# The first layer's keys cut into single matmuls between its other products, the second head's maximum ahead of g's low part, and other banks for the last pair of heads

## The chip, the cores and the metric

The kernel runs on all 8 cores of one Trainium2 chip. Each core computes its own 128 query rows of the output and exchanges nothing with the others; cores 2b and 2b+1 share the context of batch b. The metric is device time in microseconds of the slowest core. The runs of the kernel before took 213.71 and 212.91 us (median 213.31 us).

## The reference

All arithmetic is float32. The input is x (4 x 256 query rows of 256 columns) and a context `ctx_2048` of 512 rows of 256 columns per batch.

```
L0:  q = x wq', k = c wk', v = c wv'   (one head of 256)
     x = x + alpha * (softmax(q k' / 16) v) wo'
L1, twice (layers "0" and "1" of the code):
     h = layer_norm(x)
     qh = h wq + bq,  kh = [c wk + bk ; bias_k],  vh = [c wv + bv ; bias_v]    (16 heads of 128)
     x = x + concat_h( softmax(qh kh' / sqrt(128)) vh ) wo + bo
     h = layer_norm(x);  x = x + gelu(h w_fc1 + b_fc1) w_fc2 + b_fc2
```

## The kernel before, in words

**Numbers in two parts.** Each float32 operand of a product is held as a high part (HI, rounded to the fp32r type that TensorE takes) and a low part (LO, the rest). ACT writes HI as a copy, and then DVE (or GpSimd, for weights) subtracts it from the source to get LO. A product of two such operands is three matmuls: HI by LO, HI by HI, LO by HI. So each operand that one product hands to the next costs a copy on ACT, a subtraction on DVE and two semaphores.

**Engines.** The order of the work is written out by hand, one program for each engine; there is no scheduler. PE is TensorE. ACT makes high parts (`..._hi`), and the exponentials of the softmax (`exps`). DVE makes low parts (`..._lo`), the row maxima (`maximum`, L751), minus the scaled maximum (`shift_of`, L760), the sums and the scaling of the probabilities (`sums`, L771 to L776). GpSimd (POOL) makes low parts of weights (`split_lo`, L378, pieces of 128x256), the rows' reciprocal root of the layer norm (`ln_rstd`) and the bias products. SP issues all loads, in one queue.

**Pairs of heads.** Block 0 of the weights is L0; blocks 1 to 8 and 9 to 16 are the pairs of heads of the two layers, `n` in the code; a block has a half 0 (key and query weights, "kq") and a half 1 (value and output weights, "vo"). In the first five pairs of a layer the keys are computed: `keys(l, k)`, k from 0 to 9, is one head's keys for all 512 context rows, six matmuls of 512 columns into one PSUM bank, then HI (`keys_hi`) and LO (`keys_lo`) into `kS`. In the last three pairs they are not: `q_times_k` multiplies the queries by the key weights (`g_ps`, one head at a time through the same columns), and `g_parts_hi` and `g_parts_lo` (L737, L739) turn that into parts.

**Banks.** `KEY_BANKS` says into which of six banks each head's keys go: S0 and S1 are the two banks of `scores_ps`, G `g_ps`, Q `q_bank`, C `cmix_ps`, X `x_ps`. Before it writes a bank, `keys` waits until the low part of the last key head in that bank is made (`k_lo`).

**The start** (up to some 40 us). L0 runs: scores, `output_weights`, transposes, `first_mix`, `first_out`, layer norm (`ln_transposes`). Keys 0 to 4 of layer 0 lie whole between these. Then for pair 1: `queries(1)`, keys 5, `query_transposes(1)`, keys 6, `scores(1)`, `queries(2)`, keys 7, `query_transposes(2)`, keys 8 and 9, then `scores(2)` and `transposes(1)`, the transposes of the probabilities. DVE makes the low parts of the key weights of blocks 1 to 4 (`first_keys_parts_lo`, L860), GpSimd those of their query weights.

**The steps.** Then for each layer a loop over a = 0 to 8, n = n0 + a. PE issues in a step: scores(n+1), transposes(n), head_outputs(n-1), `q_times_k(n+2, 0)`, mix_context(n) (24 matmuls, with `q_times_k(n+2, 1)` between its halves in a = 3 and 4 and behind it in a = 5), attention_out(n-1) (`pT_ps<-w_vo_parts,mixS`). `q_times_k(n+2, 1)` waits until the low part of the first head's g is made, since both heads use `g_ps`. The last pair (16) has its own forms: `last_transposes` spreads the probabilities over four places in three banks, and `last_mix` writes its two halves into two banks.

Lines of the profile: L1026 is any product, L1052 query transposes, L1089 and L1090 `q_times_k`, L1132 transposes of probabilities, L1145 and L1181 the last pair's, L472 a block's high part, L481 `queries_hi`, L492 `keys_hi`, L746 `keys_lo`, L722 `query_rows`, L731 `queries_lo`, L776 the scaling of the probabilities.

## Time and profile before

| what | value |
|---|---|
| runs of the kernel before | 213.71 and 212.91 us, median 213.31 us |
| profiled execution | 212.79 us; span of its slowest core (3) 211.1 us |
| spans of the cores | 210.2 to 211.1 us |
| granted TensorE clock, mean of a core | 0.998 to 1.000 |
| PE busy | 202.4 us, 96% of the span |
| DVE, ACT, POOL busy | 166.8, 142.7, 129.9 us |

The profiled execution's time is 1.7 us longer than its span: that lies before the first and behind the last instruction. PE's matmuls are pipelined: a row's length has some 0.25 us of filling at its end in which the next row has already begun, so PE's own pace is read from one row's start to the next row's start.

### The profile page before, as it was taken

The page shows a single profiled execution, that of the slowest core. Times are in us where ns is not written, and L with a number is a line of the kernel's source. Part 1 is how long each engine was busy: PE and PEld are TensorE (multiplying, and loading weights), DVE is VectorE, ACT ScalarE, POOL GpSimd, SP SyncE. Part 2 cuts the span into 40 slices and gives each one's busy share as a digit, 9 for nine tenths or more (in the row PEclk, how much of TensorE's full clock was granted, in tenths as well). Part 3 has the DMA queues.
Part 4 walks back from the last instruction along what each step waited for, and adds up shares of the span by engine and source line. Part 5 has one row for each costly group of instructions (what it writes and reads, how often), then busy time and mean ns, then how long its engine had stood idle before and what let it go on. Part 6 is the DMA issues. An engine that isn't in the chain of part 4 may idle for free.

```text
span 211.1 us, 5498 instructions; the slowest of 8 cores (210.2 to 211.1 us)
## 1 busy us (share of the span) xinstructions
PE 202.4 (96%) x1370; PEld 181.7 (86%) x1370; DVE 166.8 (79%) x404; ACT 142.7 (68%) x313; POOL 129.9 (62%) x199
## 2 busy tenths in 40 slices
PE   6889899999999999999999999999999999999994
PEld 5668678889899898979898789999999998989884
DVE  1389888889999888888946688999998887985442
ACT  3477387778787767788946465987876767665440
POOL 1028557769988776739891532699896665729200
PEclk9999999999999999999999999999999999999999
DMA  5993779684566553444300068338523062300000
GB/s 76 302 332 92 222 214 330 208 223 118 159 193 158 163 181 107 144 124 117 113 0 3 15 165 257 118 99 201 197 29 102 2 118 84 101 3 0 0 3 25
DMA packets 11756, 26.91 MB, mean 127 GB/s; under 512 B 1456, under 2 KB 6336, under 8 KB 11728
## 3 DMA queue, kind: packets, MB, share of 16 engines
q1 hardware_dynamic: 11728, 26.57, 43.3%
q8 instruction: 13, 0.21, 0.4%
q14 instruction: 15, 0.12, 0.2%
HBM read 26.42 MB, written 0.15 MB: 126 GB/s over the span
## 4 chain that ended last, share of the span: by engine, by line
PE 82%; DVE 4%; ACT 4%; DMA 4%; issue 3%; SPq 1%; POOL 0%; DVEq 0%; ACTq 0%; POOLq 0%
PE scores_ps L1026 18%; PE cmix_ps L1169 18%; PE q_bank L1026 7%; PE pT_ps L1132 6%; PE pT_ps L1026 6%; PE x_ps L1192 6%; PE g_ps L1026 4%; DMA cT_raw<-cT 4%; PE cmix_ps L1026 2%; PE x_ps L1026 2%; PE q_bank L1052 2%; PE pT_ps L1152 1%; PE q_bank L1270 1%; PE pT_ps L1398 1%; ACT cT_raw L499 1%
## 5 line engine op out<-in xcount | busy, mean ns | idle before, releaser
L378 POOL TENSOR_TENSOR w_vo_parts<-raw_vo,w_vo_parts 128x256 fp32r<-128x256 f32 x72 | 50.9, 739 | 11.0 <-ACT w_vo_parts L472 11.0
L378 POOL TENSOR_TENSOR w_kq_parts<-raw_kq,w_kq_parts 128x256 fp32r<-128x256 f32 x64 | 46.9, 764 | 16.0 <-ACT w_kq_parts L472 16.0
L1169 PE MATMUL cmix_ps<-probsT,c_parts 128*128 128x256 f32 x360 | 47.5, 285 | 0.0
L1169 PEld LDWEIGHTS cmix_ps<-probsT,c_parts 128*128 128x128 f32 x360 | 44.7, 191 | 0.3 <-issue 0.2
L499 ACT ACTIVATE cT_raw<-scores_ps,softmax_stats 128x512 f32<-128x512 f32 x33 | 22.7, 690 | 13.4 <-DVE softmax_stats L760 12.3
L751 DVE TENSOR_REDUCE softmax_stats<-scores_ps 128x1 f32<-128x512 f32 x33 | 22.2, 679 | 0.6 <-PE scores_ps L1026 0.5
L392 POOL TENSOR_TENSOR bias_products<-q_rows,pair_rows_sb 128x256 f32<-128x256 f32 x16 | 12.6, 790 | 15.4 <-DVE q_rows L722 15.4
L788 DVE TENSOR_TENSOR probsT<-pT_ps,probsT 128x512 fp32r<-128x512 f32 (+1 forms) x32 | 20.0, 665 | 1.1 <-ACT probsT L520 0.7
L520 ACT ACTIVATE probsT<-pT_ps 128x512 fp32r<-128x512 f32 (+1 forms) x32 | 17.1, 582 | 5.4 <-PE pT_ps L1132 5.0
L776 DVE TENSOR_SCALAR cT_raw<-cT_raw,softmax_stats 128x512 f32<-128x512 f32 x32 | 18.6, 616 | 1.9 <-DVE softmax_stats L773 0.3
L1026 PE MATMUL scores_ps<-cT_parts,gS 128*128 128x512 f32 x78 | 19.1, 393 | 0.4 <-DVE cT_parts L879 0.4
L472 ACT ACTIVATE w_vo_parts<-raw_vo 128x1024 fp32r<-128x1024 f32 x18 | 18.9, 1060 | 0.0
L399 POOL TENSOR_SCALAR c_raw<-ones,softmax_stats 128x128 f32<-128x128 f32 x32 | 15.2, 483 | 6.1 <-DVE softmax_stats L773 3.1
L472 ACT ACTIVATE w_kq_parts<-raw_kq 128x1024 fp32r<-128x1024 f32 x17 | 18.1, 1065 | 0.0
L1192 PE MATMUL x_ps<-cmS,w_vo_parts 128*128 128x256 f32 (+1 forms) x120 | 17.3, 287 | 0.0
L1132 PE MATMUL pT_ps<-ident,cT_raw 128*128 128x128 f32 x124 | 16.8, 275 | 0.5 <-ACT cT_raw L499 0.4
L1026 PEld LDWEIGHTS scores_ps<-cT_parts,gS 128*128 128x128 f32 x78 | 14.1, 188 | 3.4 <-issue 0.8
L1026 PE MATMUL scores_ps<-kS,qS 128*128 128x512 f32 x60 | 16.4, 398 | 0.0
L1132 PEld LDWEIGHTS pT_ps<-ident,cT_raw 128*128 128x128 f32 x124 | 13.9, 141 | 2.3 <-issue 1.1
L481 ACT ACTIVATE qS<-q_bank 128x256 fp32r<-128x256 f32 x17 | 6.6, 386 | 13.3 <-PE q_bank L1052 12.6
L1192 PEld LDWEIGHTS x_ps<-cmS,w_vo_parts 128*128 128x128 f32 x120 | 14.9, 190 | 0.6 <-issue 0.5
L1026 PE MATMUL pT_ps<-w_vo_parts,mixS 128*128 128x256 f32 x90 | 14.4, 295 | 0.7 <-ACT mixS L549 0.7
(197 smaller groups left out, 420.6 us busy)
## 6 DMA issues: line engine op xcount, KB each, us to landing
raw_vo<-weights SPq DMA_DIRECT2D x19, 512.0 KB, 4.9
raw_kq<-weights SPq DMA_DIRECT2D x18, 512.0 KB, 5.8
pair_rows_sb<-query_rows SPq DMA_DIRECT2D x16, 128.0 KB, 4.4
pair_rows_sb<-key_shift_rows SPq DMA_DIRECT2D x16, 128.0 KB, 5.3
raw_kq<-first_weights SPq DMA_DIRECT2D x2, 256.0 KB, 5.1
cT_raw<-cT SPq DMA_DIRECT2D x1, 512.0 KB, 7.6
c_raw<-c_rows SPq DMA_DIRECT2D x1, 512.0 KB, 10.0
pair_rows_sb<-up_bias_row SPq DMA_DIRECT2D x1, 512.0 KB, 6.1
```

The costliest lines, as they stand in the source:

```text
L378: ins = nc.gpsimd.tensor_tensor(wS[half][:, s, LO, at], raw[half][:, n % RAW_SLOTS, at], wS[half][:, s, HI, at].bitcast(F32), ALU.subtract)
L399: ins = nc.gpsimd.tensor_scalar(spread[:, h], ones[:], eb[:, n % 2, h:h + 1], rz[:, n % 2, h:h + 1], ALU.mult, ALU.mult)
L472: nc.scalar.activation(wS[half][:, n % SLOTS[half], HI], raw[half][:, n % RAW_SLOTS], ACT.Copy).then_inc(w_hi[half], 1)
L499: nc.scalar.activation(probs[:, h], scores_ps[:, h], ACT.Exp, bias=shift[:, n % 2, h:h + 1], scale=SCALE if n else SCALE0, accum_out=z[:, ...
L520: nc.scalar.activation(probsT[:, HI, chunks, heads], pT_ps[:, chunks, heads], ACT.Copy).then_inc(t_hi, 1)
L751: max_marks[n, h] = mark(nc.vector.reduce_max(mx[:, n % 2, h:h + 1], scores_ps[:, h], AX_X))
L776: nc.vector.tensor_scalar(probs[:, h], probs[:, h], rz[:, s, h:h + 1], None, ALU.mult).then_inc(probs_ready, 1)
L788: nc.vector.tensor_tensor(probsT[:, LO, chunks, heads], pT_ps[:, chunks, heads], probsT[:, HI, chunks, heads].bitcast(F32), ALU.subtract). ...
L1026: ins = nc.tensor.matmul(out, lhsT(parts[0]), rhs(parts[1]), start=(i == 0 and not begun), stop=(i == len(passes) - 1 and not open_end))
L1132: ins = nc.tensor.transpose(pT_ps[:, c, h], probs[:, h, c * P:(c + 1) * P], ident[:])
L1169: ins = nc.tensor.matmul(cmix_ps[:, j], cS[:, s, c, j * P:(j + 1) * P], probsT[:, part, c], start=(c == 0 and (part, s) == (HI, LO)), stop ...
L1192: ins = nc.tensor.matmul(*lhs, start=(i == 0 and lhs is wide), stop=(i == len(terms) - 1 and lhs is wide))
```

## The change

1. **A stream of keys.** In layer 0 `keys` can be issued in pieces: `first_layer_keys(count)` issues the next `count` of the 60 matmuls of the ten key heads, wherever a head's six begin or end. Its calls are put between the products of the start: 2, 2, 6, 8, 14, 6 (before `queries(1)`), then 4, 8, 6, 4. The six of one head now stand with both LO-weight matmuls last, and wait for the weights' low part only ahead of these. Key head 5 goes into S0 rather than X.
2. **Who makes the low part of block 3's key weights.** GpSimd instead of DVE (`third_keys_lo`), ahead of the query half of blocks 3 and 4. DVE makes that of block 4 right behind the layer norm, ahead of `query_rows(1)`; keys_lo 4 and 5 go ahead of `queries_lo(1)`.
3. **ACT and SP.** `split_hi(4, 0)` goes ahead of the layer norm's high parts; `queries_hi(2)` ahead of key head 7's high part. The load of block 4 goes ahead of the row of key shifts of pair 1.
4. **g's low part.** In the steps that form g (a = 3, 4, 5 of each layer) `maximum(n+1, 1)` and its `shift_of` go ahead of `g_parts_lo(n+2, 0)`.
5. **The last pair.** The order of the four places of the transposes and of the two banks of `last_mix` is turned; the mix of pair 15 is copied out behind the last pair's probabilities, not ahead of them; two waits move behind the work that doesn't need them.

No matmul, copy, subtraction or load is added or left out.

```diff
-KEY_BANKS = ((S1, S0, G, C, S1, X, G, C, X, G), (Q, Q, S1, G, C, S0, G, C, X, G))
+KEY_BANKS = ((S1, S0, G, C, S1, S0, G, C, X, G), (Q, Q, S1, G, C, S0, G, C, X, G))
...
-ROW_KEYS, QUERY_KEYS, LATE_KEYS, SHIFT_KEYS = ((3,), (4, 5)), ((), ()), ((4, 5), (6,)), ((6, 7), (7,))
-FIRST_PAIRS = 4
+ROW_KEYS, QUERY_KEYS, LATE_KEYS, SHIFT_KEYS = ((3,), (4, 5)), ((4, 5), ()), ((), (6,)), ((6, 7), (7,))
+FIRST_KEYS_BY_DVE, THIRD = (1, 2, 4), 3
...
-        last_pT = (pT_ps[:, 0], scores_ps[:, 1, 0:2 * QN].rearrange("p (h q) -> p h q", h=2), qT_bank, pT_ps[:, 2])
-        last_cmix = (cmix_ps[:, 0], g_ps[:, 0])
+        last_pT = (scores_ps[:, 1, 0:2 * QN].rearrange("p (h q) -> p h q", h=2), qT_bank, pT_ps[:, 0], pT_ps[:, 2])
+        last_cmix = (g_ps[:, 0], cmix_ps[:, 0])
...
+            load_query_row(1)
+            load_half(4, 0)
             load_rows(1)
-            load_half(4, 0)
...
-            for n in range(1, 4):
+            for n in range(1, THIRD):
                 split_lo(n, 0, LO_PIECES // 2)
+            split_lo(THIRD, 0, 0, LO_PIECES // 2, third_keys_lo)
+            ln_rstd(0)
...
-            ln_rstd(0)
-            split_lo(4, 0, LO_PIECES // 2)
+            for n in range(THIRD, 5):
+                split_lo(n, 0, LO_PIECES // 2)
...
+            split_hi(4, 0)
             normalized_hi(0)
-            keys_hi(0, 3)
-            split_hi(4, 0)
-            keys_hi(0, 4)
+            for k in range(3, 6):
+                keys_hi(0, k)
             split_hi(5, 0)
...
+                queries_hi(n0 + 1)
                 if l == 0:
                     keys_hi(l, 2 * KEY_PAIRS[l] - 3)
-                queries_hi(n0 + 1)
...
-                    if n == LAST:
-                        cmix_hi(n - 1)
...
-                    if a < PAIRS:
-                        probsT_hi(n) if n < LAST else last_probsT_hi()
+                    if n == LAST:
+                        last_probsT_hi()
+                        cmix_hi(n - 1)
+                    elif a < PAIRS:
+                        probsT_hi(n)
...
-            keys_lo(0, 0)
...
             first_mix_parts_lo()
-            first_keys_parts_lo(3)
+            keys_lo(0, 0)
...
-                for k in ROW_KEYS[l]:
-                    keys_lo(l, k)
+                if l == 0:
+                    first_keys_parts_lo(4)
+                else:
+                    for k in ROW_KEYS[l]:
+                        keys_lo(l, k)
                 query_rows(n0)
+                if l == 0:
+                    for k in ROW_KEYS[l]:
+                        keys_lo(l, k)
                 for k in QUERY_KEYS[l]:
                     keys_lo(l, k)
-                if l == 0:
-                    first_keys_parts_lo(4)
                 queries_lo(n0)
                 for k in LATE_KEYS[l]:
                     keys_lo(l, k)
...
-                    if 1 <= a and n - 1 < LAST:
+                    if 1 <= a and n < LAST:
...
+                        cmix_lo(n - 1)
...
-                    if a + 2 < PAIRS and not has_keys(n + 2):
-                        g_parts_lo(n + 2, 0)
+                    forms_g = a + 2 < PAIRS and not has_keys(n + 2)
                     if a < PAIRS - 2:
                         maximum(n + 1, 1)
+                    if forms_g:
+                        shift_of(n + 1, 1)
+                        g_parts_lo(n + 2, 0)
                     if n == LAST:
                         last_cmix_lo()
                     if 1 <= a:
                         mix_first(n - 1)
-                    if a < PAIRS - 2:
+                    if a < PAIRS - 2 and not forms_g:
                         shift_of(n + 1, 1)
...
-            def keys(l, k):
...
+                if begin == 0:
+                    pe.wait_ge(first_keys_hi, 1) if n == 1 else pe.wait_ge(w_hi[0], n)
+                    earlier = [j for j in range(k) if KEY_BANKS[l][j] == bank]
+                    if earlier:
+                        pe.wait_ge(k_lo, number - k + earlier[-1] + 1)
...
+                passes = [(HI, c, s) for c in range(DC) for s in (LO, HI)] + [(LO, c, HI) for c in range(DC)]
+                for at in range(begin, end):
+                    part, c, s = passes[at]
+                    if at == 2 * DC:
+                        if n == THIRD:
+                            pe.wait_ge(third_keys_lo, 1)
+                        elif n in FIRST_KEYS_BY_DVE:
+                            pe.wait_ge(first_keys_lo, FIRST_KEYS_BY_DVE.index(n) + 1)
+                        else:
+                            pe.wait_ge(w_lo[0], n)
+                    ins = nc.tensor.matmul(key_ps[bank], w_part(n, part, WK)[:, c, h * DH:(h + 1) * DH], cT[:, s, c],
+                                           start=(at == 0), stop=(at == len(passes) - 1))
+                if end == len(passes):
+                    ins.then_inc(k_done, 1)
+
+            key_matmuls = [0]
+
+            def first_layer_keys(count):
+
+                while count:
+                    k, begin = divmod(key_matmuls[0], 3 * DC)
+                    end = min(begin + count, 3 * DC)
+                    keys(0, k, begin, end)
+                    key_matmuls[0] += end - begin
+                    count -= end - begin
 
             def wait_bank_keys(l, bank):
 
@@ -1135,8 +1173,9 @@
 
             def last_transposes():
                 pe.wait_ge(t_lo, 2 * LAST)
-                pe.wait_ge(v_add_done, LAST - 1)
                 for c in range(TC):
+                    if c == TC // 2:
+                        pe.wait_ge(v_add_done, LAST - 1)
...
-                pe.wait_ge(c_lo, LAST - 1)
                 for j in range(DC):
+                    if j:
+                        pe.wait_ge(c_lo, LAST - 1)
...
+            first_layer_keys(2)
             output_weights()
+            first_layer_keys(2)
             transposes(0)
-            keys(0, 0)
+            first_layer_keys(6)
             first_mix()
-            keys(0, 1)
+            first_layer_keys(8)
             first_out()
-            for k in range(2, 4):
-                keys(0, k)
+            first_layer_keys(14)
             ln_transposes(0)
-            keys(0, 4)
+            first_layer_keys(6)
 
             for l in range(LAYERS):
                 n0 = first_pair(l)
                 queries(n0)
                 behind = 2 * KEY_PAIRS[l] - KEYS_BEHIND_LN[l]
-                keys(l, behind)
+                keys(l, behind) if l else first_layer_keys(4)
                 query_transposes(n0)
-                keys(l, behind + 1)
+                keys(l, behind + 1) if l else first_layer_keys(8)
                 scores(n0)
                 queries(n0 + 1)
-                keys(l, behind + 2)
+                keys(l, behind + 2) if l else first_layer_keys(6)
                 query_transposes(n0 + 1)
-                for k in range(behind + 3, 2 * KEY_PAIRS[l]):
-                    keys(l, k)
+                keys(l, behind + 3) if l else first_layer_keys(4)
```

PE, from `ln_transposes(0)` (rows `x_ps<-ident,xT_raw`) to the transposes of pair 1's probabilities (`pT_ps<-ident,cT_raw`); rows `...<-cT_parts,w_kq_parts` are key matmuls. Before:

```order
L1026 MATMUL q_bank<-w_kq_parts,xT_parts 128x256 x6
L1026 MATMUL x_ps<-cT_parts,w_kq_parts 128x512 x6
L1052 MATMUL q_bank<-ident,q_rows 128x128 x2
L1026 MATMUL g_ps<-cT_parts,w_kq_parts 128x512 x6
L1026 MATMUL scores_ps<-kS,qS 128x512 x6
L1026 MATMUL q_bank<-w_kq_parts,xT_parts 128x256 x6
L1026 MATMUL cmix_ps<-cT_parts,w_kq_parts 128x512 x6
L1052 MATMUL q_bank<-ident,q_rows 128x128 x2
L1026 MATMUL x_ps<-cT_parts,w_kq_parts 128x512 x6
L1026 MATMUL g_ps<-cT_parts,w_kq_parts 128x512 x6
L1026 MATMUL scores_ps<-kS,qS 128x512 x6
L1132 MATMUL pT_ps<-ident,cT_raw 128x128 x8
```

Now:

```order
L1040 MATMUL scores_ps<-kS,qS 128x512 x6
L1040 MATMUL q_bank<-w_kq_parts,xT_parts 128x256 x6
L1098 MATMUL x_ps<-cT_parts,w_kq_parts 128x512 x4
L1098 MATMUL g_ps<-cT_parts,w_kq_parts 128x512 x2
L1066 MATMUL q_bank<-ident,q_rows 128x128 x2
L1098 MATMUL g_ps<-cT_parts,w_kq_parts 128x512 x4
L1040 MATMUL scores_ps<-kS,qS 128x512 x6
L1170 MATMUL pT_ps<-ident,cT_raw 128x128 x8
```

Before, 18 key matmuls stood between scores(1) and scores(2), and the last head's six behind the second pair's query transposes; now there are 10, and the last head's first two stand ahead of those transposes.

DVE in a step that forms g (the piece is the same for a = 3, 4 and 5 of each layer), the difference from before:

```order
 TENSOR_TENSOR probsT<-pT_ps,probsT 128x512 x2
+TENSOR_REDUCE softmax_stats<-scores_ps 128x1
+TENSOR_SCALAR softmax_stats<-softmax_stats 128x1
 TENSOR_TENSOR c_raw<-g_ps,gS 128x256
 TENSOR_TENSOR gS<-g_ps,c_raw 128x2x128
-TENSOR_REDUCE softmax_stats<-scores_ps 128x1
 TENSOR_TENSOR c_raw<-x_ps,c_raw 128x256
-TENSOR_SCALAR softmax_stats<-softmax_stats 128x1
 TENSOR_TENSOR x_ps<-x_ps,c_raw 128x2x128
```

The maximum and the shift have moved up past the two instructions of g's low part.

## Rows read from the trace of the kernel before

**Rows 1.** The page: span, and busy time of the engines
```profile
span 211.1 us, 5498 instructions; the slowest of 8 cores (210.2 to 211.1 us)
PE 202.4 (96%) x1370; PEld 181.7 (86%) x1370; DVE 166.8 (79%) x404; ACT 142.7 (68%) x313; POOL 129.9 (62%) x199
```

**Rows 2.** The page: chain that ended last, by engine
```profile
PE 82%; DVE 4%; ACT 4%; DMA 4%; issue 3%; SPq 1%; POOL 0%; DVEq 0%; ACTq 0%; POOLq 0%
```

**Rows 3.** Waits of PE: who for whom, us in total, times, longest
```profile
PE pT_ps L1026 <- ACT mixS L549: 0.7, 2, 0.3
...
PE g_ps L1026 <- DVE w_kq_parts L860: 0.4, 1, 0.4
```

**Rows 4.** Timeline of PE: start us, length us, ..., [idle before, who ended it]
```profile
21.69 1.00 PE L1026 MATMUL pT_ps<-cmS,kS 128*128 128x256 f32 x6 [0.38 <-ACT kS L568]
...
27.62 0.88 PE L1026 MATMUL q_bank<-w_kq_parts,xT_parts 128*128 128x256 f32 x6
...
31.95 1.52 PE L1026 MATMUL scores_ps<-kS,qS 128*128 128x512 f32 x6
33.30 0.88 PE L1026 MATMUL q_bank<-w_kq_parts,xT_parts 128*128 128x256 f32 x6
...
37.06 1.54 PE L1026 MATMUL g_ps<-cT_parts,w_kq_parts 128*128 128x512 f32 x6
...
39.80 1.04 PE L1132 MATMUL pT_ps<-ident,cT_raw 128*128 128x128 f32 x8
40.59 0.96 PE L1026 MATMUL q_bank<-w_kq_parts,xT_parts 128*128 128x256 f32 x6
```

**Rows 5.** Timeline of DVE, 21 to 40 us
```profile
21.99 0.68 DVE L860 TENSOR_TENSOR w_kq_parts<-raw_kq,w_kq_parts 128x512 fp32r<-128x512 f32 x1
...
28.95 1.16 DVE L860 TENSOR_TENSOR w_kq_parts<-raw_kq,w_kq_parts 128x512 fp32r<-128x512 f32 x1
...
32.90 1.37 DVE L751 TENSOR_REDUCE softmax_stats<-scores_ps 128x1 f32<-128x512 f32 x2 [0.24 <-PE scores_ps L1026]
...
35.61 0.69 DVE L746 TENSOR_TENSOR kS<-g_ps,kS 128x512 fp32r<-128x512 f32 x1 [0.17 <-DVE x L854]
...
37.13 0.41 DVE L731 TENSOR_TENSOR qS<-q_bank,qS 128x256 fp32r<-128x256 f32 x1
...
38.16 1.35 DVE L776 TENSOR_SCALAR cT_raw<-cT_raw,softmax_stats 128x512 f32<-128x512 f32 x2
```

**Rows 6.** Timeline of ACT, 36 to 38 us
```profile
36.30 0.39 ACT L481 ACTIVATE qS<-q_bank 128x256 fp32r<-128x256 f32 x1
...
37.32 0.60 ACT L492 ACTIVATE kS<-x_ps 128x512 fp32r<-128x512 f32 x1 [0.26 <-PE x_ps L1026]
```

**Rows 7.** Block 4's load: core 3 (issued 19.7 us), then core 1 (18.6 us)
```profile
DMA to landing us min/median/max: 5.9/5.9/5.9
DMA to landing us min/median/max: 8.1/8.1/8.1
```

**Rows 8.** Timelines of PE and DVE, steps a = 3 and 4 of layer 0
```profile
68.17 0.28 PE L1089 MATMUL g_ps<-qS,w_kq_parts 128*128 128x256 f32 x1
...
78.37 0.28 PE L1089 MATMUL g_ps<-qS,w_kq_parts 128*128 128x256 f32 x1
...
67.25 0.42 DVE L739 TENSOR_TENSOR gS<-g_ps,c_raw 128x256 fp32r<-128x256 f32 x1
67.59 0.68 DVE L751 TENSOR_REDUCE softmax_stats<-scores_ps 128x1 f32<-128x512 f32 x1
...
68.52 0.20 DVE L760 TENSOR_SCALAR softmax_stats<-softmax_stats 128x1 f32<-128x1 f32 x1
...
77.44 0.42 DVE L739 TENSOR_TENSOR gS<-g_ps,c_raw 128x256 fp32r<-128x256 f32 x1
```

**Rows 9.** Timeline of PE: the last pair's mix, first and second half
```profile
188.77 1.66 PE L1181 MATMUL cmix_ps<-probsT,c_parts 128*128 128x256 f32 x12 [0.20 <-ACT probsT L511]
190.27 1.60 PE L1181 MATMUL g_ps<-probsT,c_parts 128*128 128x256 f32 x12
```

50 lines of the change are left out of this document (24 added, 26 removed).

## Prediction, made before the changed kernel ran

> **What bounds the kernel now.** I read the page first: PE is busy 202.4 of 211.1 us [rows 1], and the chain that ended last is 82% PE [rows 2]. So time can be won only where PE stands still or starts late, and any new wait of PE in the saturated part is a loss of the same size. The list of PE's waits shows how little is left: the two longest that this change touches in the middle are 0.33 us each (0.7 in two) for `mixS` [rows 3], and in the start there are gaps of 0.2 to 0.6 us, as the 0.38 ahead of first_out [rows 4]. The timelines of PE, DVE and ACT then say when each operand was ready, which the waits don't. Everything below is a walk along those timelines with the new order of instructions. Durations: a matmul of 512 columns takes 0.23 us (six from 31.95 to 33.30 [rows 4]) and one of 256 columns 0.12 us. DVE's 128x512 subtraction from PSUM takes 0.69 us, its maximum 0.69, its scaling of one head 0.49 to 0.95 (two in 1.35) [rows 5]; ACT's copies 0.60 and, of 256 columns, 0.39 [rows 6]. From the end of a DVE or ACT instruction to the first matmul that waited for it lie 0.15 us, once 0.4.
>
> **Part 1, the stream up to scores(1).** Before first_out now stand 18 key matmuls instead of 12. They fill the gaps that PE had there: it reaches first_out at about 21.6, where before it started at 21.69 after waiting [rows 4]. By the start of scores(1) there are 50 key matmuls done instead of 42, so 8 x 0.23 = 1.86 us of PE's work lie earlier. But the layer norm's own chain (ACT, DVE, GpSimd, DVE) is not shortened: with keys_lo(0) off DVE's way it runs about 0.1 to 0.2 us earlier, and queries(1) starts at 27.4 instead of 27.62 [rows 4]. From there to scores(1) again stand 12 key matmuls. Behind queries(1), k6's LO half waits for DVE's low part of block 4's key weights, which starts at 27.7 beside GpSimd's pieces for blocks 3 and 4. The same instruction took 0.68 us at 21.99 and 1.16 us at 28.95 [rows 5]. I take 1.16: ready at 28.9 to 29.0, where PE wants it at 28.6. query_rows(1) follows it on DVE, then keys_lo(3), which k7 in bank C waits for: another 0.2 us. So scores(1) starts at S = 31.5 (weights' low part in 0.68) to 31.95 (in 1.16, with the slower release of 0.4), and I take 31.75, against 31.95 [rows 4]: gain 0.2.
>
> The Trainium skill (SBUF, "Who interferes with whom") states that a DVE instruction with two SBUF inputs and a GpSimd instruction that reads SBUF exclude each other for a whole instruction. The two lengths of L860 fit that; by the rule the penalty is any value up to a whole GpSimd piece, so the stall could be 0.2 us longer than I take, which alone moves the sum little.
>
> **Part 2, from scores(1) to transposes(1).** Here the gain turns over. PE goes on: scores 1.35 us, queries(2) 0.71, four matmuls of k8 0.93: at S + 3.0 it comes to k9, in bank G, ahead of query_transposes(2). k9 waits for keys_lo(6), the last user of G. On DVE that still stands behind both maxima, both shifts, query_rows(2) and the stage bias: it ran from 35.61 to 36.30, S + 4.35 [rows 5]. None of these moved, and all hang on scores(1). So PE stands at k9 from S + 3.0 to S + 4.5: **a new wait of 1.5 us**. Before, k9 stood at 37.06, behind all this, and waited for nothing [rows 4].
> What is queued behind it matters more than the wait. query_transposes(2) comes at S + 4.96 (before: 35.41, S + 3.46) and ends at S + 5.35. ACT now makes queries_hi(2) ahead of key head 7's high part and of the bias exponentials: S + 5.45 to 5.82, then head 7 to S + 6.35 [rows 6]. DVE then has keys_lo(7) to S + 7.1, queries_lo(2) to 7.45 (before: 37.54, S + 5.59 [rows 5]), sums to 7.95, and the two scalings from S + 8.05: with GpSimd idle there 0.49 each, to S + 8.95. The second head's transposes start at S + 9.1, and queries(3) behind them at S + 9.8 = 41.55, with S = 31.75. Before it started at 40.59 [rows 4]. **Loss 0.95 us**, in which the gain of part 1 is counted already; scores(2), reached earlier, only waits for queries_lo(2). The bounds: with S = 31.5, 0.7; with S = 31.95, the slow release and the scaling at 0.95 + 0.49 as at 38.16 [rows 5], 1.8. I take 1.1 with a part of the slow release. From here PE is saturated and the shift stays.
>
> **Part 3, g's low part, six steps.** In a = 5 `mix_hi` waits on ACT behind the second head's exponentials, and these for the shift. This comes 1.1 us earlier, and the 0.33 us wait of PE [rows 3] goes: gain 0.33 in each layer. In a = 3 and 4 PE waits for nothing now, but `q_times_k(n+2, 1)` stands in the middle of the mix and needs the low part of the first head's g. In a = 3 that ended at 67.67, and PE came at 68.17 [rows 8]: 0.36 us to spare behind the release. Now the maximum (0.68, and 0.1 for its own semaphore) and the shift (0.20) go first [rows 8]: maximum from 66.6, shift to 67.57, g from 67.5, its second instruction to 68.44, PE at 68.58: a wait of 0.4. In a = 4 DVE had stood 0.26 us waiting for ACT ahead of g, so the end goes from 77.86 only to 78.42, PE at 78.57 against 78.37 [rows 8]: 0.2. Layer 1 has the same distances. Per layer 0.4 + 0.2 - 0.33 = 0.27 lost: **0.55 us** for both. Bounds: 0.66 gained (if the waits are covered) to 0.9 lost.
>
> **Part 4, the last pair.** The transposes begin 0.35 us earlier, as they no longer wait for value_biases, and the mix's first half starts at 188.15 instead of 188.77 [rows 9]. It ends at 189.8. But its second half now needs bank C free, and the copy of pair 15's mix goes behind four copies on ACT (to 189.3) and on DVE four subtractions (189.4 to 190.1): second half at 190.25, where it was 190.27 [rows 9]. What hangs on the second half starts as before. **Gain 0**; bounds 0.4 gained (the copies sooner), 0.1 lost.
>
> **The rest costs nothing.** The split of `keys` in layer 1 moves a wait behind four matmuls; the weights were there long before. GpSimd's query halves of blocks 3 and 4 come by 29.5, used from queries(3) on. split_hi(4) ahead of the normalized copies is free if block 4's load lands by 25 us: it took 5.9 us from 19.7 behind the key-shift row [rows 7], and now goes ahead of that row. If it doesn't land in time, the layer norm waits (below).
>
> **The sum** against the profiled execution: 212.79 + 1.1 + 0.55 + 0 = 214.4 us. The median of the runs shown, 213.31, is 0.5 above that execution; I forecast a time between, **214.7 us**, 0.6% slower than before.
>
> **Rivals.**
> *The stream's lead is kept.* If the waits at k9 and behind it are covered (scores(1) earlier than I have it, or DVE's row ahead of keys_lo(6) shorter), 1.86 us of PE's work have really moved into gaps: 213.31 - 1.86, and with part 3 anywhere in its bounds 210.8 to 212.3, say 211.9. For it: PE's gaps in the start are real, and about 2 us. Against it: S + 3.0 against S + 4.35 is measured on both sides. It decides where scores(1) starts: below 31.0 the whole chain gives time back. Chance 0.22.
> *The changes cancel,* 212.8 to 213.6: the lead pays for half of the wait and part 3 is level. Chance 0.15.
> *Block 4 lands late.* On core 1 the load took 8.1 us [rows 7]. ACT then holds its 1.06 us copy ahead of the high parts of the layer norm, so queries(1) and all behind it come up to 1 us later on that core: 215.7. Against it: the row that went ahead of it in the queue is gone. Chance 0.12.
> *TensorE's clock falls.* PE stands 1.5 us at k9, and about as long again in scores(2) and ahead of the transposes; the trace has the full clock granted throughout, and no stretch with so much idle time, so nothing in it excludes a fall to the 1.2 GHz level. Ten microseconds at half pace would give 218 or more. Chance 0.03.
> *The forecast,* 213.7 to 215.6: chance 0.48.
>
> About 2% (4.3 us) is what a verdict on this kernel can tell from no change, and nearly all cases lie within it. The range 211.8 to 216.0 leaves out some 0.1 below and 0.08 above. Faster by over 2%: 0.01; within 2%: 0.95; slower: 0.04.
>
> **What would show it.** In the new trace: PE idle of about 1.5 us ahead of key matmuls into g_ps near 35 us, ended by DVE's kS; query_transposes(2) near 36.7 instead of 35.41; the transposes of pair 1 near 40.8; waits of 0.2 to 0.4 us ahead of L1127 into g_ps in the steps a = 3 and 4, ended by gS, and none for mixS in a = 5; first_out with no wait ahead of it. I would be wrong if scores(1) starts before 31 us, if k9 goes through without a wait, or if the mix of the last pair's second half starts well before its first half's old end.

## The result and the profile after

The changed kernel takes 215.28 us (median of 11 runs, 214.81 to 216.49); the kernel before, beside it, 213.12 us (10 runs, 212.62 to 213.71). The ratio is 1.0114, 95% interval 1.0091 to 1.0138: slower by 2.2 us between the two medians, 2.4 by the ratio. The forecast was 214.7 us and the range 211.8 to 216.0.

Some executions of most kernels, the one before too, are several us longer because one or more cores are, and the ratios leave those over 1.5% above the fastest out.

The core spans of the changed kernel's runs have a median of 212.8 us; those of the kernel before, in the later groups of runs, 210.6. The profiled execution took 217.23 us, because one of its cores was special. Spans and granted clocks of the cores, the lines of it that matter:

```profile
core 2: 212.5 us, clock 1.000
core 3: 212.6 us, clock 1.000
core 4: 215.5 us, clock 0.992
core 7: 213.3 us, clock 1.000
die 0 (median of its cores): 212.6 us, clock 1.000
```

I read core 3 for the steps of the prediction, since it is undisturbed, and core 4 for what happened to it. The page is that of core 4, and answers to [rows 1, 2]:

```profile
span 215.5 us, 5518 instructions; the slowest of 8 cores (212.5 to 215.5 us)
PE 204.7 (95%) x1370; PEld 182.9 (85%) x1370; DVE 164.8 (76%) x403; ACT 144.1 (67%) x313; POOL 130.4 (61%) x201
...
PE 76%; DVE 9%; issue 6%; DMA 4%; ACT 2%; SPq 1%; DVEq 0%; ACTq 0%
```

PE's share of the chain that ended last falls from 82 to 76%, and DVE's rises from 4 to 9%: PE now waits for DVE where it did not. Who it waits for, on core 3 (us in total, times, longest):

```profile
PE g_ps L1098 <- DVE kS L754: 1.3, 1, 1.3
PE scores_ps L1040 <- DVE qS L739: 0.8, 1, 0.8
PE g_ps L1127 <- DVE gS L747: 0.7, 2, 0.4
PE scores_ps L1098 <- ACT w_kq_parts L569: 0.4, 1, 0.4
PE cmix_ps L1221 <- DVE cmS L801: 0.2, 1, 0.2
```

The wait for `mixS` of [rows 3] is gone. All five lines are new. The first, at k9, the second and the third were forecast; the fourth was not. The fifth is the second half of the last pair's mix, discussed at last_pair_alone.

To see where the time went I cut each core's span in **three stretches**, by starts of PE's instructions: the first from the scores of L0 to first_out, the second from there to queries(3), the third to the end of the last matmul. Medians over the eight cores of one profiled execution (starts of rows, subtracted):

| kernel | first | second | of it scores(1) to queries(3) | third | median core span, all undisturbed runs | ratio to before (interval) |
|---|---|---|---|---|---|---|
| before | 9.33 | 18.92 | 8.65 | 167.84 | 210.6 | 1 |
| changed | 10.16 (9.70 to 13.04) | 20.12 | 9.88 | 168.59 | 212.8 | 1.0114 (1.0091 to 1.0138) |
| after_again | 9.58 | 20.11 | 9.88 | 168.65 | 212.8 | 1.0113 (1.0063 to 1.0162) |
| g_order_back | 9.63 | 20.19 | 9.88 | 167.53 | 211.7 | 1.0041 (1.0004 to 1.0078) |
| first_keys_late | 10.13 | 20.10 | 9.88 | 168.62 | 213.1 | 1.0065 (1.0044 to 1.0086) |
| k9_behind | 9.95 | 18.63 | 8.40 | 168.63 | 211.3 | 0.9995 (0.9964 to 1.0026) |
| three_undone | 10.15 | 18.63 | 8.40 | 167.52 | 210.6 | 0.9937 (0.9913 to 0.9961) |
| sixth_low_early | 9.75 | 18.66 | 8.40 | 168.67 | 211.3 | 1.0025 (1.0004 to 1.0046) |
| g_order_last_only | 9.53 | 20.12 | 9.88 | 166.81 | 210.9 | 1.0020 (0.9993 to 1.0047) |
| mended | 10.18 | 18.63 | 8.41 | 166.74 | 209.8 | 0.9956 (0.9921 to 0.9992) |
| last_pair_alone | 9.33 | 18.90 | 8.63 | 167.87 | 210.5 | 0.9996 (0.9984 to 1.0008) |
| last_pair_and_g5 | 9.28 | 18.91 | 8.63 | 167.10 | 209.7 | 0.9959 (0.9943 to 0.9974) |
| seventh_low_behind | 10.10 | 18.42 | 8.19 | 166.96 | 209.8 | 0.9954 (0.9927 to 0.9981) |
| fewer_ahead | 9.26 | 18.35 | 8.55 | 167.00 | 208.6 | 0.9954 (0.9929 to 0.9978) |

The four kernels of the first group (g_order_back to three_undone) ran on a chip on which the kernel before had a mean clock of 0.985 to 0.995 on nearly every core and a median core span of 211.4 instead of 210.6, while most of their own cores ran at 1.0. So their ratios flatter them by some 0.4%; for these I go by the spans and stretches. The other two groups ran where both clocks were 1.0.

### The profile page after: what moved, and what is told of

Same layout as the page of the kernel before. It is cut to its first block, busy times and chain, and to the rows that moved or that the text cites. A ratio compares the mean times of both kernels' runs of the same rounds, so it can differ in the third digit from the quotient of the medians.

```text
span 215.5 us, 5518 instructions; the slowest of 8 cores (212.5 to 215.5 us)
## 1 busy us (share of the span) xinstructions
PE 204.7 (95%) x1370; PEld 182.9 (85%) x1370; DVE 164.8 (76%) x403; ACT 144.1 (67%) x313; POOL 130.4 (61%) x201
## 4 chain that ended last, share of the span: by engine, by line
PE 76%; DVE 9%; issue 6%; DMA 4%; ACT 2%; SPq 1%; DVEq 0%; ACTq 0%
PE cmix_ps L1208 16%; PE scores_ps L1040 13%; PE pT_ps L1170 6%; PE x_ps L1232 6%; PE pT_ps L1040 5%; DMA raw_kq<-weights 4%; PE scores_ps L1098 4%; PE q_bank L1040 3%; PE g_ps L1098 3%; PE cmix_ps L1098 3%; PE g_ps L1127 2%; PE q_bank L1066 1%; DVE softmax_stats L759 1%; PE pT_ps L1191 1%; PE cmix_ps L1040 1%
## 5 line engine op out<-in xcount | busy, mean ns | idle before, releaser
L383 POOL TENSOR_TENSOR w_kq_parts<-raw_kq,w_kq_parts 128x256 fp32r<-128x256 f32 x66 | 47.8, 756 | 15.9 <-ACT w_kq_parts L479 15.9
L1170 PE MATMUL pT_ps<-ident,cT_raw 128*128 128x128 f32 x124 | 17.3, 278 | 0.3
L1040 PE MATMUL q_bank<-w_kq_parts,xT_parts 128*128 128x256 f32 x96 | 15.1, 290 | 0.1
```

Of the source, the lines that this page charges most:

```text
L383: ins = nc.gpsimd.tensor_tensor(wS[half][:, s, LO, at], raw[half][:, n % RAW_SLOTS, at], wS[half][:, s, HI, at].bitcast(F32), ALU.subtract)
L1040: ins = nc.tensor.matmul(out, lhsT(parts[0]), rhs(parts[1]), start=(i == 0 and not begun), stop=(i == len(passes) - 1 and not open_end))
L1170: ins = nc.tensor.transpose(pT_ps[:, c, h], probs[:, h, c * P:(c + 1) * P], ident[:])
```

## The experiments

### One part undone at a time

**g_order_back.**

```diff
+                    if a + 2 < PAIRS and not has_keys(n + 2):
+                        g_parts_lo(n + 2, 0)
                     if a < PAIRS - 2:
                         maximum(n + 1, 1)
-                    if forms_g:
-                        shift_of(n + 1, 1)
-                        g_parts_lo(n + 2, 0)
...
-                    if a < PAIRS - 2 and not forms_g:
+                    if a < PAIRS - 2:
```

> The changed kernel with part 4 alone undone: g's low part again ahead of the second head's maximum and shift. I read three stretches of each core: from the start of L0's scores to first_out (9.3 us before; 9.7 to 10.7 on seven cores of the changed kernel, 13.0 on the eighth), from first_out to queries(3) (18.9; 20.1), and from queries(3) to the last matmul (167.8; 168.6). Theory A, the order of g's low part alone makes the third stretch longer (PE's waits for gS of 0.36 us in a = 3 and 0.14 in a = 4, less the wait for mixS of 0.33): the third stretch goes back to 167.8 within 0.2, those waits vanish and the one for mixS returns, the first two stay, and the time falls by 0.75 us to about 214.5. Rival B, the last pair's banks or a shift of ACT and DVE against PE make it longer: the third stretch stays at 168.4 or more and the time within 0.3 of 215.3.

The third stretch went from 168.59 to 167.53, so part 4 costs 1.06 us, twice the forecast; the first two stretches stayed, and the median core span fell by 1.1. Theory A holds. The median of all ten times is 215.8, that of the seven below 218 us 214.81, near the forecast 214.5. In five of the ten a core had a mean clock below 0.994. Two of the three above 218 are not among these five, and the trace of one, the profiled execution, shows what happened there. Core 6 has a mean clock of 1.000 and a span of 217.2 us, and its scores of L0 start at 16.32 us, where those of the other cores start between 11.41 and 12.29. PE on core 6, and then on core 0, the same twelve matmuls:

```profile
12.05 2.65 PE L1038 MATMUL g_ps<-qS,w_kq_parts 128*128 128x128 f32 x12
```
```profile
9.36 1.45 PE L1038 MATMUL g_ps<-qS,w_kq_parts 128*128 128x128 f32 x12
```

From 7.65 to some 17 us PE of core 6 worked at about half the pace of core 0, and the recorded clock of those stretches is 1.00. So a recorded clock of 1.00 does not prove full pace. Core 7 of sixth_low_early (216.2 us, clock 1.000, scores of L0 at 15.86) shows the same. All of it lies ahead of the changed part, and why it comes is open.

The mechanism of part 4, in the timeline of PE of the changed kernel, core 3, step a = 3:

```profile
69.44 0.36 PE L1127 MATMUL g_ps<-qS,w_kq_parts 128*128 128x256 f32 x1 [0.36 <-DVE gS L747]
```

and of DVE there:

```profile
67.33 0.67 DVE L759 TENSOR_REDUCE softmax_stats<-scores_ps 128x1 f32<-128x512 f32 x1
68.11 0.21 DVE L768 TENSOR_SCALAR softmax_stats<-softmax_stats 128x1 f32<-128x1 f32 x1
68.24 0.41 DVE L745 TENSOR_TENSOR c_raw<-g_ps,gS 128x256 f32<-128x256 f32 x1
68.76 0.42 DVE L747 TENSOR_TENSOR gS<-g_ps,c_raw 128x256 fp32r<-128x256 f32 x1
```

The g part that ended 0.50 us ahead of PE's matmul in [rows 8] now ends 0.26 ahead of it and releases it. The step, from its transposes to the next step's, is 10.82 us instead of 10.23: 0.59 longer for a recorded wait of 0.36. The rest is PE refilling: behind a wait the start of the next row is late by the wait plus some 0.2 us, as the end of the row before it is counted as busy. In a = 4 it is 0.37 for a wait of 0.14.

**first_keys_late.**

```diff
-            first_layer_keys(2)
             output_weights()
-            first_layer_keys(2)
             transposes(0)
-            first_layer_keys(6)
+            first_layer_keys(10)
```

> The changed kernel with the stream's first four matmuls moved behind transposes(0) (2, 2, 6 becomes 0, 0, 10). Theory A, the first two key matmuls stand ahead of output_weights and wait for block 1's weights, which land late and at another time on each core (PE's wait for the high part: none to 1.9 us in the profiled execution, with a clock at half pace for 4 us behind the longest one): the wait is gone, the first stretch is 9.6 to 10.0 us on every core, no core's clock falls there, the spans of the cores lie within 1 us of one another, and the time falls by 0.5 to 1.0 us to about 214.5. Rival B, the four matmuls only fill time in which PE would wait for w_vo_parts and cT_raw anyway, and the slowest core is slow for another reason: first stretch 10.2 us or more on several cores and the time within 0.3 of 215.3.

Half a miss. The wait is gone and the cores are even (first stretch 10.10 to 10.38, six runs within 215.13 to 215.65, none with a core's clock below 0.994). But the stretch is 10.13, no shorter than the changed kernel's median of 10.16, and the median core span 213.1, not below 212.8. So behind transposes(0) the four matmuls are not free. Ahead of it they are, where block 1's weights are there in time: in after_again (below), four cores run them without a recorded wait and have first stretches of 9.36 to 9.46 us with all 18 matmuls, against 9.33 in the kernel before with 12. PE, core 0 of after_again, the scores of L0, the first two key matmuls with no idle time before them, and first_out:

```profile
11.78 1.55 PE L1040 MATMUL scores_ps<-cT_parts,gS 128*128 128x512 f32 x6
13.24 0.71 PE L1098 MATMUL scores_ps<-cT_parts,w_kq_parts 128*128 128x512 f32 x2
21.22 0.90 PE L1040 MATMUL pT_ps<-cmS,kS 128*128 128x256 f32 x6
```

So the early place is the better one on such a core, and what it costs elsewhere is the wait for the weights. The length of that wait differs from core to core and from run to run. Whether all four would be free between `output_weights` and transposes(0), where they would want the weights some 1.4 us later, was not tried.

What it waits for, in the timeline of ACT of the changed kernel, core 2:

```profile
12.32 1.15 ACT L569 ACTIVATE w_kq_parts<-raw_kq 128x512 fp32r<-128x512 f32 x2 [0.45 <-DMA raw_kq<-weights]
```

and on core 4, ACT and then PE:

```profile
13.35 1.15 ACT L569 ACTIVATE w_kq_parts<-raw_kq 128x512 fp32r<-128x512 f32 x2 [1.93 <-DMA raw_kq<-weights]
```
```profile
14.23 0.70 PE L1098 MATMUL scores_ps<-cT_parts,w_kq_parts 128*128 128x512 f32 x2 [1.95 <-ACT w_kq_parts L569]
```

Block 1's key weights landed at 12.3 us on one core and 13.3 on the other. In the kernel before PE wants them behind transposes(0), at 15.7 on core 4, and none of its cores waits. Behind the wait of 1.95 us, core 4 in stretches of 2 us (columns: stretch, length, PE, PEld, DVE, ACT, POOL busy, clock, DMA share, GB/s):

```profile
12.00:14.00 2.00, 0.28 (x2) 0.00 (x0) 1.23 (x3) 0.65 (x2) 0.00 (x0) 1.00 1.01 356
14.00:16.00 2.00, 1.77 (x10) 1.71 (x11) 1.29 (x2) 1.17 (x3) 0.48 (x1) 0.77 0.97 350
16.00:18.00 2.00, 2.00 (x9) 1.70 (x9) 0.00 (x0) 0.60 (x1) 2.00 (x3) 0.50 0.34 114
18.00:20.00 2.00, 2.00 (x11) 1.77 (x10) 1.57 (x4) 1.36 (x3) 0.17 (x1) 0.88 0.27 68
```

The clock went to its lower level, 1.2 GHz (0.50), and with the wait core 4 took 3.7 us more for the first stretch than the kernel before (13.04 against 9.33). That is how its span comes to 215.5. The Trainium skill ("TensorE: Matmul & The Clock Gate", "HAM oscillation — how this bites in real kernels") describes this pattern, a wait for a DMA after which PE works on at half rate; the trace agrees, with 0.50 granted behind this wait. The page tells of such a wait in every tile of a loop; here it was a single one, of 1.95 us.

**k9_behind.**

```diff
-                keys(l, behind + 2) if l else first_layer_keys(6)
+                keys(l, behind + 2) if l else first_layer_keys(4)
                 query_transposes(n0 + 1)
-                keys(l, behind + 3) if l else first_layer_keys(4)
+                keys(l, behind + 3) if l else first_layer_keys(6)
```

> The changed kernel with the last key head's first two matmuls (bank G) moved behind query_transposes(2) (6, 4 becomes 4, 6). Theory A, the wait of 1.3 us for keys_lo(6) costs because query_transposes(2), and with them the second head's low parts, the sums and the scaling, are queued behind it: the second stretch falls from 20.1 to between 18.9 and 19.2 us, query_transposes(2) come 1.9 us earlier, a wait of about 1 us for kS stays on PE but costs nothing, and the time falls by 1.0 us to about 214.3. Rival B, the stretch is longer because PE has less work left for it or because the low part of block 4's key weights now stands ahead of the second pair's rows on DVE: the second stretch stays at 19.8 or more, and the time within 0.4 of 215.3.

Scores(1) to queries(3) fell from 9.88 to 8.40, less than in the kernel before, and the median core span by 1.5 us. The time is 213.86 us, where 214.3 was expected. PE, core 3 of the changed kernel and then of this one:

```profile
31.44 1.52 PE L1040 MATMUL scores_ps<-kS,qS 128*128 128x512 f32 x6
...
35.95 0.70 PE L1098 MATMUL g_ps<-cT_parts,w_kq_parts 128*128 128x512 f32 x2 [1.34 <-DVE kS L754]
36.48 0.38 PE L1066 MATMUL q_bank<-ident,q_rows 128*128 128x128 f32 x2
36.62 1.17 PE L1098 MATMUL g_ps<-cT_parts,w_kq_parts 128*128 128x512 f32 x4
37.63 0.63 PE L1040 MATMUL scores_ps<-kS,qS 128*128 128x512 f32 x2
39.10 1.27 PE L1040 MATMUL scores_ps<-kS,qS 128*128 128x512 f32 x4 [0.84 <-DVE qS L739]
...
41.32 0.96 PE L1040 MATMUL q_bank<-w_kq_parts,xT_parts 128*128 128x256 f32 x6
```
```profile
34.50 0.41 PE L1066 MATMUL q_bank<-ident,q_rows 128*128 128x128 f32 x2
35.70 1.60 PE L1098 MATMUL g_ps<-cT_parts,w_kq_parts 128*128 128x512 f32 x6 [0.79 <-DVE kS L754]
37.14 1.52 PE L1040 MATMUL scores_ps<-kS,qS 128*128 128x512 f32 x6
```

A wait for the same instruction still stands there, 0.79 us, and costs nothing: in "mended" (below), which has this order too and no wait at k9, the stretch is 8.41. What cost was the order: query_transposes(2) behind the wait.

**three_undone** is the three edits together.

> The changed kernel with all three edits of this group together: g's low part first again, the first four key matmuls behind transposes(0), the last key head behind query_transposes(2). If the three causes are separate (theory A), the gains add: 215.3 - 0.75 - 0.7 - 1.0 = 212.8 us, 0.3 below the kernel before, with stretches of 9.8, 19.0 and 167.8. If they share a cause (PE only changes which operand it waits for, rival B), the sum falls short: 213.5 or more.

The stretches are additive to 0.1 us: 10.15, 18.63 and 167.52. The median core span is 210.6, 2.2 below the changed kernel, and equal to that of the kernel before where that kernel ran at full clock. So the ratio of 0.9937 is mostly the low clock of its partner on that chip. The expected 212.8 us came out at 212.70, but of its terms the one for the first stretch, 0.7, did not come, the second brought 1.5 instead of 1.0 and the third 1.07 instead of 0.75. That the total fits is luck.

### What makes k9 wait, and which order of g is good

**after_again**, the changed kernel once more on another chip.

> The changed kernel itself once more, beside the kernel before and the other kernels of this group on one chip. All theories: stretches of 9.7 to 11 us (first, uneven over the cores), 20.1 and 168.6, and 1.0 to 1.3% above the kernel before. Theory A (the clock falls where a core's block 1 lands late): the runs spread over more than 1.5 us, and runs above 216 us have one core with a mean clock near 0.991. Rival: the slow runs of the changed kernel have nothing to do with the first wait, and the clock is 1.0 in them.

Ratio 1.0113 and 215.34 us: the result stands. Of its four runs one is above 216 us (216.38), and it is the one with a core below 0.994, as theory A has it. But the four lie within 1.2 us, not over more than 1.5, and one such run is little to go by.

**sixth_low_early.**

```diff
-ROW_KEYS, QUERY_KEYS, LATE_KEYS, SHIFT_KEYS = ((3,), (4, 5)), ((4, 5), ()), ((), (6,)), ((6, 7), (7,))
+ROW_KEYS, QUERY_KEYS, LATE_KEYS, SHIFT_KEYS = ((3,), (4, 5)), ((4, 5), ()), ((6,), (6,)), ((7,), (7,))
```

> The changed kernel with DVE's low part of key head 6 (keys_lo(6)) moved ahead of the maxima of pair 1, into the 1.1 us in which DVE waits for scores(1); PE's order is untouched. If k9's wait for that one instruction is the whole cause of the longer second stretch (theory A), the wait of 1.3 us ahead of k9 is gone although k9 still stands ahead of query_transposes(2), and from the start of scores(1) to queries(3) it takes 7.5 to 8.1 us (9.9 in the changed kernel, 8.65 before, 8.4 with k9 moved behind): the time falls by about 1.9 us against the changed kernel. If the work left for PE or the order of ACT's copies sets that stretch (rival B), it stays above 8.5 us.

PE's order is that of the changed kernel, k9 still stands ahead of query_transposes(2), and its wait is gone: so keys_lo(6) alone was its cause. The time fell by 1.6 us against after_again in the same group. But the stretch came to 8.40 and not to 7.5 to 8.1, exactly as in k9_behind, so something else holds it there. DVE, core 3:

```profile
34.76 0.41 DVE L862 TENSOR_TENSOR x<-x,stage_bias 128x256 f32<-128x256 f32 x1
36.60 0.69 DVE L754 TENSOR_TENSOR kS<-cmix_ps,kS 128x512 fp32r<-128x512 f32 x1 [1.43 <-ACT kS L499]
37.21 0.41 DVE L739 TENSOR_TENSOR qS<-q_bank,qS 128x256 fp32r<-128x256 f32 x1
```

DVE stands 1.43 us ahead of keys_lo(7), because ACT copies that head behind queries_hi(2), and queries_lo(2) is queued behind it although its operand has been there since 36.00.

**g_order_last_only.**

```diff
+                    late = forms_g and a + 3 == PAIRS
+                    if forms_g and not late:
+                        g_parts_lo(n + 2, 0)
                     if a < PAIRS - 2:
                         maximum(n + 1, 1)
-                    if forms_g:
+                    if late:
                         shift_of(n + 1, 1)
                         g_parts_lo(n + 2, 0)
```

> The changed kernel with the second head's maximum ahead of g's low part only in a = 5 of each layer; in a = 3 and 4 g's low part is first again. Theory A (the order loses in a = 3 and 4, where the second head's product stands in the middle of the mix, and wins in a = 5): the waits for gS of 0.36 and 0.14 us go and the one for mixS does not come back; the third stretch is 167.0 us within 0.2, against 168.6 in the changed kernel and 167.5 with the order undone everywhere. Rival B (what a = 5 wins is given back in the next step, where the changed kernel's step is 0.36 us longer than before): 167.4 or more.

The third stretch is 166.81: against 167.53 with the old order everywhere, the order in a = 5 wins 0.36 us a layer, and in a = 3 and 4 it loses 0.89 a layer (168.59 less 166.81, halved). Theory A, and 0.2 more than expected. Rival B has a part in it too: on core 3, from transposes to transposes, the step a = 5 of layer 0 takes 9.23 us instead of 9.87, and the next one 7.39 instead of 7.02, so over half of what the first wins is given back. The trace shows a second place for the fall of the clock, on core 1. DVE there:

```profile
36.04 1.00 DVE L862 TENSOR_TENSOR x<-x,stage_bias 128x256 f32<-128x256 f32 x1 [1.51 <-DMA stage_bias<-stage_bias_rows]
37.21 0.69 DVE L754 TENSOR_TENSOR kS<-g_ps,kS 128x512 fp32r<-128x512 f32 x1 [0.17 <-DVE x L862]
```

and the same core in stretches of 2 us:

```profile
35.00:37.00 2.00, 0.00 (x0) 0.00 (x0) 0.96 (x1) 1.32 (x4) 2.00 (x4) 1.00 1.02 413
37.00:39.00 2.00, 0.95 (x3) 0.68 (x4) 0.73 (x2) 0.00 (x0) 1.30 (x2) 0.82 1.03 399
39.00:41.00 2.00, 2.00 (x8) 1.61 (x7) 0.46 (x1) 1.43 (x5) 0.00 (x0) 0.50 1.00 327
```

A late row of stage bias holds keys_lo(6), k9 waits 3.53 us instead of 1.34, and the clock falls to 1.2 GHz: scores(1) to queries(3) takes 12.59 us on this core instead of 9.88. Core 6 of the same execution, with a wait of 2.15 us and a mean clock of 0.992, takes 10.91. The kernel before has the same order on DVE there, but k9 stands behind more work.

**mended** is the four edits together: first_keys_late, k9_behind, sixth_low_early and g_order_last_only.

> The changed kernel with four edits: the first four key matmuls behind transposes(0), the last key head behind query_transposes(2), keys_lo(6) ahead of the maxima, and the second head's maximum ahead of g's low part only in a = 5. Theory A: first stretch 10.1, scores(1) to queries(3) 7.6 to 8.0, third 167.0, and with 10.2 from first_out to scores(1) 294.9 to 295.4 less 100 over the whole, that is 1.2 us below the kernel before (0.55%). Rival B: the gains overlap, since with k9's wait gone DVE's row of pair 2 is late at the next place; no more than 0.6 us below the kernel before.

The sum in this expectation is miswritten; its stretches add to 195.1, and those of the kernel before to 196.1, so it stands for 1.0 us and not 1.2. Measured: 10.18, 18.63 and 166.74, and 0.44% faster than the kernel before (212.10 against 213.00 us), between theory A and rival B's 0.6 us. The two edits at k9 overlap: each alone gives 8.40, and both together 8.41. In its profiled execution core 2 has a mean clock of 0.992 and a span of 212.8 us: there PE waits 1.75 us for a low part ahead of L0's product g, and the granted clock is 0.53 and 0.62 in the stretches from 12 to 16 us.

### Without the stream, and with a better one

**last_pair_alone** and **last_pair_and_g5** start from the kernel before: part 5 alone, and part 5 with the condition `late` of above.

> The kernel before with part 5 alone (places and banks of the last pair, the copy of pair 15's mix behind the last pair's probabilities, the two waits). The third stretch is 167.84 us before and 167.53 in the changed kernel with the order of g's low part undone, so 0.3 is open. Theory A (the last pair's own doing): the third stretch is 167.5 to 167.7, and the time 0.2 to 0.3 us below the kernel before. Rival B (0.15 of it comes from the keys at the border of the layers or from how the start hands over): 167.7 or more, and no difference in the time.

Third stretch 167.87 against 167.84, ratio 0.9996 (0.9984 to 1.0008): rival B. Part 5 is worth nothing. PE in the changed kernel, core 3, the lines that answer to [rows 9]:

```profile
189.82 1.87 PE L1221 MATMUL g_ps<-probsT,c_parts 128*128 128x256 f32 x12
191.94 0.83 PE L1221 MATMUL cmix_ps<-probsT,c_parts 128*128 128x256 f32 x5 [0.24 <-DVE cmS L801]
```

The first half's wait of 0.20 is gone, and the second half has one of 0.24, for the copy of pair 15's mix.

> The kernel before with part 5 and with the second head's maximum ahead of g's low part in a = 5 only; the start is that of before. Theory A (the stream, mended or not, is what costs, and the order in a = 5 wins 0.36 us a layer on its own): first and second stretches 9.33 and 18.9, third 166.8 to 166.9, the time 0.9 to 1.0 us below the kernel before (ratio 0.9955), and no slower than the kernel 'mended' (0.9956). Rival B (the gain in a = 5 needs the other hand-over of the changed start): third stretch 167.3 or more, ratio 0.998 or more.

Third stretch 167.10 instead of 166.8 to 166.9, but the time as expected: 0.9959 (0.9943 to 0.9974), 212.11 us. Nothing of the stream is in it. This is the steadiest gain of all versions: its six runs lie within 211.86 to 212.44, and no core's clock fell.

**seventh_low_behind** is "mended" with

```diff
-ROW_KEYS, QUERY_KEYS, LATE_KEYS, SHIFT_KEYS = ((3,), (4, 5)), ((4, 5), ()), ((6,), (6,)), ((7,), (7,))
+ROW_KEYS, QUERY_KEYS, LATE_KEYS, SHIFT_KEYS = ((3,), (4, 5)), ((4, 5), ()), ((6,), (6,)), ((), (7,))
...
                 sums(n0)
+                if l == 0:
+                    keys_lo(l, 7)
```

> The kernel 'mended' with DVE's low part of key head 7 moved behind the low part of pair 2's queries and the scaling of pair 1. With k9's wait gone, scores(1) to queries(3) took 8.40 us in every version, not 7.6. Theory A: DVE stands 1.4 us at keys_lo(7) for ACT's copy of that head, and queries_lo(2) and the scaling are queued behind it; moved, the stretch is 7.6 to 7.9 us and the time falls by 0.5 to 0.8 us against 'mended'. Rival B: what is won there is given back, as the next maxima come behind keys_lo(7) instead: the third stretch grows by the same 0.6.

A third of what was expected. Scores(1) to queries(3) fell from 8.41 to 8.19, the third stretch grew by 0.22, and the ratio is that of "mended": what is won is given back, as rival B has it, only smaller. The place of the wait moved once more: DVE now stands for ACT's bias exponentials and then has its scaling at 1.41 us instead of 1.05 in "mended". DVE, core 3:

```profile
37.46 0.33 DVE L779 TENSOR_SCALAR softmax_stats<-softmax_stats 128x1 f32<-128x1 f32 x2 [0.43 <-ACT softmax_stats L511]
...
38.17 1.41 DVE L784 TENSOR_SCALAR cT_raw<-cT_raw,softmax_stats 128x512 f32<-128x512 f32 x2
```

**fewer_ahead** is seventh_low_behind with the stream at 0, 0, 6, 8, 14, 6, 4, 8, 4, 10.

> The kernel 'seventh_low_behind' with four of the 18 key matmuls ahead of first_out moved to the end of the stream, behind the second pair's query transposes. Theory A (in the first stretch 18 matmuls are more than PE's gaps hold: 10.15 us against 9.33 with 12): first stretch 9.35 to 9.7, the second at most 0.3 longer, the time 0.1 to 0.5 us lower. Rival B (PE has no gap behind the transposes either): the second stretch is 0.8 longer and the time 0.2 to 0.4 higher.

First stretch 9.26, second 18.35: 14 matmuls ahead of first_out fit into PE's gaps; 18, all behind transposes(0), do not. Core spans have a median of 208.6 us, 2.0 below the kernel before and 1.2 below seventh_low_behind. But the time, 211.94 us (5 runs), and the ratio, 0.9954 (0.9929 to 0.9978), are no better than theirs: here the cores lie far apart, 208.0 to 210.2 us in the profiled execution, and the slowest one counts. Scores(1) to queries(3) alone takes 8.2 us on three cores and 8.95 and 9.08 on two. On the core with 9.08, DVE waits for the stage bias until 34.50, and then 1.45 us for ACT's high part of pair 2's queries (low part at 36.84). The stage bias is a load that lands late there; that loads are behind the whole spread is likely, but I have not taken one away to show it.

## Why the prediction was right, and where it was not

The direction and the main mechanism, the wait at k9, were right. Two terms were wrong or too small, and both misses lengthen the time; the number stayed close because they are small, because some 0.3 us were won at a place that nothing in the prediction names (below), and because the kernel before came in at 213.12 and not 213.31. That part is luck.

1. *Part 1, up to scores(1), 0.2 gained.* **Wrong; this is the step that failed.** From the scores of L0 to scores(1) core 3 took 20.21 us instead of 19.59: 0.6 lost. "They fill the gaps that PE had there" took a gap for free room. The first two matmuls need block 1's weights, whose landing I had not looked up for this place, only for block 4. That wait decides it: on four cores of after_again without it the first stretch is 9.36 to 9.46, so the gap was real and the matmuls nearly free there, but not a gain of 0.2 either. With the wait it is 9.7 to 10.7, and 13.04 where the clock fell too. Moved behind transposes(0) the four matmuls don't fit (10.13), and without them it is 9.26. On core 3 this was hidden, as its execution of before began late (L0's scores at 12.36 against 11.23), so first_out came at 21.22 and the forecast of "about 21.6" seemed to hold.
2. *The price of block 4's low part.* 1.16 us assumed, 1.22 measured; the wait behind it 0.20, where 0.3 to 0.4 was forecast. The further 0.2 for keys_lo(3) came: from query_transposes(1) to k7 it takes 0.39 us (29.13 to 29.52), from query_transposes(2) to the next row 0.14. By the Trainium skill ("SBUF — State Buffer", "Who interferes with whom") a DVE instruction with two SBUF inputs and a GpSimd instruction that reads SBUF shut each other out; this row, at 27.23 beside three GpSimd pieces from 26.29, agrees with it.
3. *Part 2.* **Right.** k9's wait 1.34 us with a start at S + 4.51 (forecast S + 4.5), query_transposes(2) at S + 5.04 (4.96), queries(3) at S + 9.88 (9.8). Stretch 9.88 against 8.65: 1.2 lost. The reason is shown twice, by taking away the wait's cause and by taking away what is queued behind it.
4. *Part 3, 0.55 lost.* **Right in all three signs, too small by half**: 1.06. This is the term of the sum that was mis-sized. a = 3 costs 0.59 and not 0.4, a = 4 0.37 and not 0.2, as each wait cost some 0.2 us more than its recorded length; the order in a = 5 wins 0.36 a layer, next step included (0.33).
5. *Part 4, 0.* **Right**, 0.0, by the wait that I named.
6. *Clock, chance 0.03.* Too low, and at another place: the fall is no whole-kernel event but hits a core in some executions, by 2 to 3 us, behind the wait for block 1's weights or that at k9, and in "mended" behind one ahead of both. On core 0 of g_order_back it fell to 0.86 and 0.81 from 24 to 28 us with no idle time of PE over 0.31 us near it, so a long wait is not the only thing that a fall can follow. The kernel before has such cores too, in 4 of its 49 runs in the two later groups, besides one run in which four cores fell far lower, where the changed kernel has them in 3 of 16 runs; so few don't tell by how much the change makes them more frequent. In two of the changed kernel's twelve executions one or two cores have a mean clock of 0.991 or 0.992 (217.23 and 216.40 us); two others above 216 us have all cores at 0.998 or more, so a recorded fall is one reason for long runs and not the only one; the late start of g_order_back's core 6 is the other that a trace shows. I priced the fall as ten microseconds at half pace; on core 4 the stretches of 0.77, 0.50 and 0.88 come to an estimated 3.4 us at the lower level.
7. *Block 4's load late, chance 0.12.* Not seen; it was other loads, block 1's and the stage bias. On core 1 of g_order_last_only the stage bias held DVE for 1.51 us, and k9 waited 3.53 us instead of 1.34.

The sum against the profiled execution came out as 214.4; by the stretches it is 0.8 + 1.2 + 0.75 = 2.8 in the profiled execution and 0.25 + 1.2 + 0.8 = 2.25 in after_again, where the first wait was shorter, against 1.65 forecast. The median of the core spans rose by 2.2 and the time by 2.2.

**Left open.** The third stretch with the old order of g is 167.53 with the changed start and 167.84 with the old one; part 5 is not the reason (last_pair_alone). From transposes to transposes, 0.1 to 0.2 of it stands at the border of the layers and 0.17 in the last pair, but which edit of the start brings it was not tried. Why the kernel before ran at a clock of 0.99 on one chip and the changed versions at 1.0 was not looked into either.

## What to carry to other kernels

Ask of a wait not how long it is but what is queued behind it: the same wait for keys_lo(6) cost 1.5 us ahead of the query transposes and nothing behind them. Work moved forward into gaps of PE is free only where its own operands, loads among them, are there in time: the same four matmuls cost nothing on some cores and 1.95 us of wait on another. Look up the landing of each on every core, since with eight cores the slowest one counts. Price each new wait at its length plus PE's refill (here 0.2 us). An order that helps in one step of a loop can cost in the others: here one condition separated 0.36 us won per layer from 0.89 lost.

## What the runs showed of the hardware that I had not expected

- A single wait of PE of 1.95 us, at 12.3 us, and one of 3.53 us, at 34.5 us, were each followed by the lower clock level, 0.50 in one stretch of 2 us and 0.77 to 0.88 in those beside it, while most other cores of the execution stayed at 1.0. So was one of 1.75 us at 9 us on core 2 of "mended". Waits of 1.3 to 1.5 us at k9 on the other cores were not. On core 0 of g_order_back the clock fell to 0.81 without such a wait.
- A core can work at half pace while its recorded clock is 1.00: twelve matmuls of 128 columns took 2.65 us on core 6 of g_order_back and 1.45 on core 0, in the same execution, both at 1.00.
- The same load lands at times 1 us apart on cores of one execution (12.3 and 13.3 us), with the DMA share at 1.0.
- A recorded wait of PE of 0.14 us made its step 0.37 us longer, one of 0.36 us 0.59.
